# Selecting every fourth batch's source rows on TensorE in the third edge stage, and scaling the messages on ScalarE

**Trace summary.** The page is one execution under the profiler, slowest core; times in us unless marked ns, Lnnn a source line. Parts: engine busy times, 40 slices in busy tenths (PEclk is TensorE's granted clock), DMA queues, the critical chain, the costliest instruction groups (busy, mean ns, idle before and its releaser), DMA issues. The chain is left out here.

```text
span 6651.0 us, 98345 instructions
## 1 busy us (share of the span) xinstructions
PE 4545.3 (68%) x27820; PEld 2993.9 (45%) x27820; DVE 4006.7 (60%) x7260; ACT 1885.1 (28%) x6315; POOL 3324.2 (50%) x3146
## 2 busy tenths in 40 slices
PE   3777777777777666676555555553777777739998
PEld 2333333333334333333345455553444444418997
DVE  4455444454545666666555555554676666688997
ACT  1333333333333000000133333331000000016775
POOL 3433333333331655555366666663566666615554
PEclk7888787878888888888667777776999998969999
DMA  2222222222221111111111111111343434411111
GB/s 80 55 54 56 52 53 52 53 51 52 53 56 32 39 39 38 39 38 36 22 31 32 32 33 32 33 32 36 106 110 107 110 107 119 112 53 48 50 48 34
DMA packets 491031, 368.29 MB, mean 55 GB/s; under 512 B 348138, under 2 KB 383995, under 8 KB 490963
## 3 DMA queue, kind: packets, MB, share of 16 engines
q1 hardware_dynamic: 387027, 274.59, 14.6%
q0 software_dynamic: 96960, 86.66, 7.3%
q10 hardware_dynamic: 6976, 6.23, 0.3%
HBM read 331.61 MB, written 35.49 MB: 55 GB/s over the span
## 5 line engine op out<-in xcount | busy, mean ns | idle before, releaser
L983 POOL DMA_INDIRECT edge_src_rows<-table_wh,edge_gather_idx x806 | 781.5, 970 | 1172.0 <-DVE edge_small L1102 928.1
L1012 PE MATMUL edge_sums_ps<-edge_onehot_src,edge_halves 128*128 128x512 bf16 x4840 | 1040.8, 360 | 303.1 <-issue 295.1
L866 POOL DMA_INDIRECT edge3a_src_rows<-table_h,edge3a_gather_idx x808 | 762.2, 943 | 556.9 <-issue 274.2
L866 POOL DMA_INDIRECT table_cat<-table_hn,table_gather_idx x792 | 772.9, 976 | 451.3 <-issue 339.9
L1881 PE MATMUL edge3a_z_ps<-Wz,edge3a_both_ends_t 128*128 128x396 f32 x1616 | 693.7, 578 | 366.1 <-DVE edge3a_terms L1974 328.6
L1088 DVE TENSOR_SCALAR edge_onehot_src<-layer_node_row,edge_src_col,edge_magnitude 128x1568 bf16<-128x1568 f16 x605 | 413.0, 683 | 844.2 <-remote 584.4
L1386 POOL DMA_INDIRECT edge_src_rows<-table_h,edge_gather_idx x608 | 610.8, 1005 | 546.2 <-issue 183.7
L1012 PEld LDWEIGHTS edge_sums_ps<-edge_onehot_src,edge_halves 128*128 128x128 f16 x4840 | 427.1, 104 | 859.4 <-issue 519.4
L1881 PEld LDWEIGHTS edge3a_z_ps<-Wz,edge3a_both_ends_t 128*128 128x128 f32 x1616 | 332.4, 216 | 670.1 <-DVE edge3a_terms L1974 374.1
L1974 DVE SCALAR_TENSOR_TENSOR edge3a_terms<-edge3a_z_ps,att_z 128x792 f32<-128x792 f32 x404 | 385.8, 978 | 405.2 <-DMA edge_edge_attr<-in_ea 237.5
L1654 PE MATMUL edge_msg_ps<-rR,edge_cat_t 64*128 64x128 f32 x1616 | 208.0, 432 | 546.1 <-issue 389.6
(11 more groups left out here) (342 smaller groups left out, 8022.1 us busy)
## 6 DMA issues: line engine op xcount, KB each, us to landing
edge_dst_row<-in_dst_row SPq DMA_DIRECT2D x102, 512.0 KB
edge3a_dst_row<-in_dst_row SPq DMA_DIRECT2D x102, 512.0 KB
edge_window<-table_wh SPq DMA_DIRECT2D x816, 32.5 KB
edge3a_window<-table_h SPq DMA_DIRECT2D x816, 32.0 KB
edge_edge_attr<-in_ea SPq DMA_DIRECT2D x101, 256.0 KB
kept_rows<-edge3a_src_rows SPq DMA_DIRECT2D x101, 256.0 KB
edge3b_src_rows<-kept_rows SPq DMA_DIRECT2D x101, 256.0 KB
edge_edge_attr<-in_ea SPq DMA_DIRECT2D x101, 128.0 KB
```

What stands on the lines that cost most here:

```text
L866: nc.gpsimd.indirect_dma_start(self.slot(b, j), None, self.table[:, :], bass.IndirectOffsetOnAxis(ap=self.idx[b][:, j:j + 1], axis=0)).the ...
L983: nc.gpsimd.indirect_dma_start(g[q][:, j, :], None, k.t_wh[:, :], bass.IndirectOffsetOnAxis(ap=idx[q][:, j:j + 1], axis=0)).then_inc(gathe ...
L1012: mm = pe.matmul(acc[:, i, 0:w], halves[q][:, j, a, :, :].rearrange("p h d -> p (h d)"), hot[:, o:o + w], start=first and a == 0, stop=False)
```

**Timings so far.**

| | before |
|---|---|
| median of 3 runs | 6664.2 us (6650.1 to 6680.7) |
| the profiled execution's own time | 6653.2 us |
| its span | 6651.0 us |
| granted clock of TensorE over the span | 0.819 |
| granted clock, 3500 to 4500 us (third edge stage) | 0.72 |
| granted clock, 5900 to 6600 us (last edge stage) | 0.92 |
| busy in 3500 to 4500 us: PE, DVE, ACT, POOL | 547.8, 529.3, 370.8, 634.1 us |
| additions of the third edge stage, first and last start | 3354.3 and 4544.7 us |

**Reference program.**

```python
N, E = 3125, 103125 (edges with the loops)
def _mlp(x, ln_w, ln_b, W, b):
    h = _layer_norm(x, ln_w, ln_b)
    h = h @ W.T + b
    return jax.nn.leaky_relu(h, 0.01)
hn = _mlp(node_z, node_ln_w, node_ln_b, node_W, node_b)
he = _mlp(edge_z, edge_ln_w, edge_ln_b, edge_W, edge_b)
msg = jnp.concatenate([hn[src], he], axis=-1)
emb_edge = _mlp(msg, red_ln_w, red_ln_b, red_W, red_b)
...
msg_sum = jax.ops.segment_sum(emb_edge, dst, num_segments=n_nodes) + emb_local
z = msg_sum / (deg + 1.0)[:, None]
```

**Patch.** VectorE builds, for every fourth batch, one-hots of the source number within its half of the node table (13 blocks of 128 nodes, each 128x1024 in f16), four or five of them between the additions of three of the four batches. TensorE multiplies them with the table, split into a high and a low f16 part for each half, the first 512 edges behind the message matmuls of the batch before (`choose(m, 0)`), the others ahead of the fourth batch's transposes (`choose(m, 1)`). VectorE masks the half that the node is not in (`take`), and TensorE brings the parts together in PSUM with the transposes, which become products with the identity (`both_parts`). GpSimd gathers only the other three batches. The inverse deviation is now taken ahead of the additions, and ScalarE multiplies the messages by it with eight activations behind its copy of the transposes. Ahead of the stage the table is loaded, scaled by a power of two and split; the setup stores three more tables of source numbers.

```diff
 class Gather:
     def load(self, sp, t, h, q, m):
         b = 2 * q + h
+        if b >= self.buffers:
+            return
...
     def gather(self, nc, pool, t, h, q, m, kept=None):
         b = 2 * q + h
+        if b >= self.buffers:
+            return
...
 def edge2(nc, k, cat, ga, catTp_ready):      # TensorE
+                def choose(m, a):
+                    for b in range(HALVED):
+                        if a == 0:
+                            pe.wait_ge(hot_ready, HALVED * m + b + 1)
+                        mm = pe.matmul(by_bank, parts[:, b, :, :, :].rearrange("p s c d -> p (s c d)"),
+                                       ring[b][:, a * 512:(a + 1) * 512], start=(b == 0), stop=(b == HALVED - 1))
...
+                def both_parts(b):
+                    for a in (0, 1):
+                        pe.matmul(by_bank, back[:, a, :], rowsT[:, a * 512:(a + 1) * 512], start=(a == 0), stop=False)
+                    for i in range(B // 2):
+                        mm = pe.matmul(catTp[:, i, :], cat[b][:, i, :, :].rearrange("p a d -> p (a d)"), k.ident[:, :],
+                                       start=False, stop=(i == B // 2 - 1))
+                    mm.then_inc(catTp_ready, 1)
...
-                        pe.wait_ge(ga.gathered[b], B * 16 * (m + 1))
+                        if b == TAKEN:
+                            pe.wait_ge(taken, 2 * m + 1)
+                            choose(m, 1)
+                        else:
+                            pe.wait_ge(ga.gathered[b], B * 16 * (m + 1))
...
+                        if b == TAKEN:
+                            pe.wait_ge(taken, 2 * m + 2)
+                            both_parts(b)
...
                         mm.then_inc(rp_ready, 1)
+                        if b == TAKEN - 1:
+                            if isinstance(t, int) and t == 1:
+                                pe.wait_ge(parts_ready, 1)
+                            choose(m, 0)
...
                                                                    # ScalarE
+                def scaled(n):
+                    act.wait_ge(inv2, n)
+                    wait_past(act, u_b, n - 1)
+                    for j in range(B):
+                        a = act.activation(u[:, j, :], rp[:, j, 0:D], ACT.Copy, scale=st[:, 5, j:j + 1])
+                    a.then_inc(u_sc, 1)
...
                         act.activation(catT[:, :, :], catTp[:, :, :], ACT.Copy).then_inc(catT_ready, 1)
+                        if not (first and h == 0):
+                            scaled(n - 1)
...
                                                                    # VectorE
+                def hot(m, b):
+                    if b == 0:
+                        dve.wait_ge(half_loaded, 16 * (m + 1))
+                    wait_past(dve, hot_used, HALVED * (m - 1) + b + 1)
+                    dve.tensor_scalar(ring[b][:, :], half[:, :], node_no[:, b:b + 1], None,
+                                      ALU.is_equal).then_inc(hot_ready, 1)
+
+                def take(m, a):
+                    if a == 0:
+                        dve.wait_ge(side_loaded, 32 * (m + 1))
+                        dve.wait_ge(chosen, m + 1)
+                    else:
+                        dve.wait_ge(hot_used, HALVED * (m + 1))
+                    cols = slice(a * 512, (a + 1) * 512)
+                    dve.tensor_tensor(rowsT[:, cols], by_bank, side[:, cols], ALU.mult).then_inc(taken, 1)
...
                 def message(n, h):
-                    dve.wait_ge(std2_ready, n)
-                    dve.reciprocal(st[:, 5, :], st[:, 4, :]).then_inc(inv2, 1)
-                    dve.wait_ge(inv2, n)
-                    dve.tensor_tensor(u[:, :, :], rp[:, :, 0:D], over(st[:, 5, :], D),
-                                      ALU.mult).then_inc(u_sc, 1)
                     dve.wait_ge(u_sc, n)
...
-                def add(n, h, t):
+                def add(n, h, t, m=0, hots=range(0)):
                     dve.wait_ge(sums_ready, n)
-                    accumulate(nc, dve, k, sums, D + 1, t, h, n, added)
+                    for j, base in enumerate(window_starts(nc, k, DVE, t, h)):
+                        dve.wait_ge(added[j - 2], n if j != 1 else n + 1)
+                        acc = k.acc[j % 2][0:D + 1, bass.ds(base, P)]
+                        dve.tensor_tensor(acc, acc, sums[0:D + 1, j, :], ALU.add).then_inc(added[j], 1)
+                        if j < len(hots):
+                            hot(m, hots[j])
+
+                def due(t, m, b):
+                    if b == 2 or not live_group(t, m, b):
+                        return range(0)
+                    return {TAKEN: range(0, 4), 0: range(4, 9), 1: range(9, HALVED)}[b]
...
+                        n, b = 2 * t + h + 1, 2 * q + h
+                        edge_row(n, b)
                         if not (first and h == 0):
                             onehot(dve, k, oh[1 - h][:, :, :], t - 1 + h, 1 - h, row).then_inc(oh_ready, 1)
+                            inverse(n - 1)
+                        if b == TAKEN:
+                            take(m, 0)
                         if not first:
-                            add(n - 2, h, t - 1)
+                            add(n - 2, h, t - 1, m + (b == TAKEN), due(t, m, b))
...
+                        if b == TAKEN:
+                            take(m, 1)
                         if not (first and h == 0):
                             message(n - 1, 1 - h)
```

More of the change, by code:

```diff
@@ L42 @@
 GROUPS = -(-USED // (2 * GROUP)) * 2
+TAKEN = GROUP - 1
 NB = -(-(N + P) // P)
 NPAD = NB * P
+HALVED = NB // 2
+LOWER = HALVED * P
 PB = 2 * B
@@ L164, in behind_one, with live_group @@
     return (t, 1, q, m) if h == 0 else (t + 1, 0, 1 - q, m + q)
+def live_group(t, m, b):
+    return not isinstance(t, int) or GROUP * (m + (b == TAKEN)) + TAKEN < USED
 def rounds(b):
@@ L223, in setup @@
         run_h = c.sb("src_run_h", [P, TILES], F16)
+        half_h = c.sb("src_in_half", [P, TILES], F16)
+        side_h = c.sb("src_side", [P, 2, TILES], F16)
+        half_ready = c.sem("src_halves_ready")
         w1 = c.sb("adj_v", [P, TILES])
@@ L267, in _ @@
                              ).then_inc(run_stored, 16)
-                sp.wait_ge(run_stored, 16)
+                sp.wait_ge(half_ready, 3)
+                sp.dma_start(k.t_half.rearrange("n e -> (n e)").rearrange("(p e) -> p e", p=P), half_h[:, :]
+                             ).then_inc(run_stored, 16)
+                for i in (0, 1):
+                    sp.dma_start(k.t_side[i].rearrange("n e -> (n e)").rearrange("(p e) -> p e", p=P), side_h[:, i, :]
+                                 ).then_inc(run_stored, 16)
+                sp.wait_ge(run_stored, 64)
                 sp.wait_ge(loaded, 16 * (len(loads) + len(blocks)))
@@ L335, in _ @@
                 step(dve.tensor_tensor(w1[:, :], w1[:, :], dst_f[:, :], ALU.mult))
+                dve.tensor_scalar(side_h[:, 0, :], run_i[:, :], float(LOWER), None, ALU.is_lt).then_inc(half_ready, 1)
+                dve.tensor_scalar(side_h[:, 1, :], run_i[:, :], float(LOWER), None, ALU.is_ge).then_inc(half_ready, 1)
+                dve.wait_ge(half_ready, 2)
+                dve.scalar_tensor_tensor(half_h[:, :], side_h[:, 1, :], -float(LOWER), run_i[:, :], ALU.mult,
+                                         ALU.add).then_inc(half_ready, 1)
                 dve.wait_ge(soft_ready, 2)
@@ L839, with __init__ @@
 class Gather:
-    def __init__(self, c, k, table, slot, free):
-        self.k, self.table, self.slot, self.free = k, table, slot, free
+    def __init__(self, c, k, table, slot, free, buffers=4):
+        self.k, self.table, self.slot, self.free, self.buffers = k, table, slot, free, buffers
         self.idx = [c.sb(f"gather_idx{b}", [P, B], I32) for b in range(4)]
@@ L1256, in _ @@
                                 ).then_inc(copied, 1)
[L1259 to L1266, removed]
 def run_marks(dve, k, ids, src, loop, turn, counts_t, carry_t, carry, ps, step, loaded, ready, turned, carry_ready, carried):
@@ L1583, in edge2 @@
         fixed = c.ps("constants_ps", [P, 512])
+        ring = [c.sb(f"onehot_src{b}", [P, ROWS], F16) for b in range(HALVED)]
+        half = c.sb("src_in_half", [P, ROWS], F16)
+        side = c.sb("src_side", [P, ROWS], F16)
+        rowsT = c.sb("src_rows_t", [P, ROWS], F16)
+        hn = c.sb("node_rows", [P, 2, HALVED, HALF])
+        parts = c.sb("node_parts", [P, HALVED, 2, 2, HALF], F16)
+        back = c.sb("parts_to_rows", [P, 2, P], BF16)
+        sum4 = c.sb("sum_of_parts", [P, HALF])
+        node_no = c.sb("node_no", [P, HALVED])
+        ones = c.sb("ones", [1, P])
+        most = c.sb("largest", [P, 4])
+        prep, hn_loaded, abs_ready, most_ready, most_turned, power_ready, power_spread, scaled_ready, high_ready, parts_ready = c.sems(
+            "prep_step", "node_rows_loaded", "magnitudes_ready", "largest_ready", "largest_in_psum", "power_ready",
+            "power_in_psum", "scaled_ready", "high_parts_ready", "parts_ready")
```

(108 more changed lines are left out.)

2 lines of the change are left out of this document (1 added, 1 removed).

**Estimate beforehand.** It took a TensorE and VectorE cycle as the bound: 58.8 us against 49.2 a group, times 25 groups 240 us, plus some 12 for preparation, less 60 for the clock, giving 6850 us, between 6700 and 6950.

**Outcome.** Run time went up by 1.4%.

| | before | after |
|---|---|---|
| median (8 runs each, same chip) | 6666.07 us (6650.12 to 6680.74) | 6762.78 us (6741.20 to 6776.33) |
| ratio | 1 | 1.0143, 95% interval 1.0126 to 1.0159 |
| the profiled execution's own time | 6653.2 us | 6790.7 us |
| its span | 6651.0 us | 6788.9 us |
| third edge stage, first to last ScalarE copy of the turned rows | 1234.1 us | 1337.6 us |

The kernel became slower by 97 us. The two profiled executions lie further apart than the medians (138 us): the stage itself is 103.5 us longer and its preparation 6.9 us (table stored to first copy, 41.1 to 47.9 us); the stages ahead of it, 19.5 us longer in this execution, and those behind it, 8 us longer, weren't pursued.

The account below looks back on a forecast made before the run.

Parts of the forecast that it names:

- the cycle it was added up from: Third edge stage: a loop through TensorE and VectorE, not GpSimd, sets the pace, 12.3 us a batch, 49.2 for four.
- GpSimd is no limit; a quarter of the gathers less frees nothing: Third edge stage: GpSimd gathers four batches ahead and rests until a buffer comes free; fewer gathers free nothing on the cycle.
- The sum of 12.3 us: One batch before the change: 6.74 us from sums to copy, addition starting at 7.50 and taking 1.76, multiplication 0.69, message matmuls 2.08.
- Scaling on ScalarE: 0.9 us less a batch: Multiplication moved from behind VectorE's addition to eight ScalarE activations of 0.245 us: about 11.4 us a batch, 0.9 less.
- Four periods of a group: Four batches after the change: 12.9 us with five one-hots, 12.4 with four, 15.1 and 18.4; 58.8 against 49.2.
- Thirteen selections before the sums of the third batch: 3.7 us: Third batch of a group: thirteen selections at 0.285 us stand before its sums, 11.4 + 3.7 = 15.1 us.
- The fourth batch: take, one-hots, second take, products, copy: Fourth batch: additions, four one-hots and second take (11.8 us), products estimated at 2.0, copy, scaling and matmuls: 18.4 us.
- A higher clock gives 60 us: Third edge stage: denser TensorE work raises the granted clock a little from 0.72, taking 60 us off.
- the rival: Clock rises to 0.92, saving 194 us; one-hots hidden in VectorE's waits save some 100; about 6620 us; chance of faster 0.13.
- Preparation: 12 us: Ahead of the third edge stage: preparing the table's parts adds some 12 us.

**Why the prediction was right in its direction, and wrong in its reasons.**

Forecast was 6850 us (6700 to 6950), slower with 0.80; measured 6762.8, slower by 1.4%. The loss comes from the scaling on ScalarE: with the multiplication back on VectorE and the selection kept, the kernel took 6730.5 us against 6725.4 of before on the same chip (ratio 1.0011); with the scaling and no selection it took 6744.5 (1.0031). The main cause that the selection gains nothing is that TensorE's results are signalled late while gathers are in flight, so the selected batch cannot use the time that its missing gathers free. VectorE's additions, and the second take behind them, begin only when the gathers that GpSimd issues behind the previous batch's copy have landed, and from the first take to ScalarE's copy some 7 us more pass. So the interval from that copy to the selected batch's grew from 12.24 to 22.70 us, while the one behind it, the only one without gathers, shrank only from 12.26 to 7.50 us (19.80 and 5.00 us with the selection alone). That the range held the measured time is luck: the cycle it was added up from did not set the pace, and its errors have both signs.

- *GpSimd is no limit; a quarter of the gathers less frees nothing.* This step failed, and it is the one everything else rested on. Eight gathers, from first issue to landing, made the 12.26 us of a batch; with six of eight the kernel took 6464.1 us instead of 6725.4, with none 6224.0. GpSimd's busy share, 63%, hid it: of the rest, 2.1 us a batch are the 0.30 us between its gathers, and 2.3 us the wait for the last transfer and the signal behind it. The sum of 12.3 us out of TensorE's and VectorE's rows came out right because it took 6.74 us from sums to copy as work, of which 3.49 us (4016.91, the transposes' modelled end, to the copy at 4020.40) were waiting. The prediction explained that gap away with the words that the end "is modelled". The Trainium skill ("Perfetto Trace Analysis", on the Tensor Engine instruction) does say that TensorE's end time is estimated from the instruction's size. Here model and start of the copy agree within 0.04 us where no gather is in flight (4038.47 and 4038.51 in the kernel after), so a gap of microseconds comes with the gathers and not with the model alone.
- *Scaling on ScalarE: 0.9 us less a batch.* Wrong sign. Alone it gave a ratio of 1.0031, with a median interval of 12.43 us. In the group of four of the changed kernel it costs 3.7 us (54.2 against 50.4 with VectorE's multiplication). Into the batch behind the selected one it costs 2.5 us, 1.7 of them because the message matmuls follow the copy by 2.39 us instead of 0.65. Into the selected batch it costs 2.9 us, mainly because in 13 of 22 groups GpSimd goes on to the next gathers with a pause of 0.3 to 1.6 us, and TensorE's edge part, which the first take waits for through VectorE, is then signalled 5 to 14 us behind the copy; with one wait on GpSimd that keeps a pause of 2.2 us, 1.5 of the 2.9 us came back and the ratio was 1.0106. In the other two intervals it gains 1.6 us.
- *Four periods of a group, from the start of one batch's sums to the next's: 12.9, 12.4, 15.1 and 18.4 us, together 58.8.* Measured so, they are 9.1, 12.1, 17.7 and 15.2, together 54.2 (means of 22 groups). The first, with five one-hots between the additions, was most mis-sized: no gather delays the signals behind the selected batch, and the additions start 4.1 us behind the start of the sums (4034.77 to 4038.89) where 7.5 were taken. These 3.8 us are most of why the loss came out half as large as forecast.
- *Thirteen selections before the sums of the third batch: 3.7 us.* They took 4.8 us in the interval shown, but are no cost: with 2 of 13 blocks selected the third period fell to 11.9 us and the fourth rose to 20.6, and the kernel took 6766.3 us, no less. They run while the signals are held anyway.
- *The fourth batch: take, one-hots, second take, products, copy.* The serial chain was named well, but what it waits for was not: its first take starts 12.2 us behind the copy of the batch before, at the landing, in 8 of 22 groups, and 14.6 to 19.1 us behind it in the 13 groups with the short pause.
- *A higher clock gives 60 us; by the rival 194, at 0.92.* The granted clock rose from 0.72 to 0.77 in 3500 to 4500 us. What it gave back isn't separable; TensorE's faster work inside a held batch ends at the same landing.
- *Preparation: 12 us.* 6.9 measured.

Open: 2.0 of the 3.7 us a group that scaling and selection cost together remain after the wait, and no run takes them apart further.

**What to carry to other kernels.**

When a consumer starts well after its producer's recorded end, look at what else ends just before it starts: a gap that closes a fixed time after the last gather (2.4 to 2.8 us here, median 2.46) points to the gathers, not to an error of the model. Test it by taking some of the gathers away before pricing anything else: one run with six of eight would have shown 2.7 us a batch. Moving work to an idle engine gains only where that work's chain sets the pace; here it lengthened the intervals that nothing else held.

**What was not expected of the hardware.**

- TensorE's results are signalled late while indirect gathers of GpSimd are in flight. By the semaphore events of the kernel before, the sums' signal comes 3.4 us (median of 95) after their modelled end and the transposes' 3.1 us; without gathers, 0.01 to 0.02 us (all 101 batches of the last edge stage, and the same stage in the kernel without gathers). The copy behind the transposes starts 2.46 us (median) after the last gather's issue, and a gather lands 2.08 us after its issue. Not always does a signal wait for the whole batch: in the kernel after, the transposes' came before the last gathers had landed in the 13 of 22 groups with the short pause. The Trainium skill ("DMA: Bandwidth & Descriptors", on the anatomy of a DMA on the gpsimd path) gives about 2.0 us plus the bytes' time for a DMA of that path; the trace agrees, with 2.08 us for 16 KB. No run here tells why a signal of TensorE waits for it, or whether the matmuls themselves are late.
- Not every signal is held: that of the message matmuls passed within 0.08 us (median of 94 with gathers in flight) in the kernel before. It is not the kind of matmul that decides: with six gathers of eight the same signal came 3.9 us late (median of 97). What does was not tried.
- A wait added on GpSimd made the changed kernel faster (6735.65 against 6762.78 us, with before at 6664.18 and 6666.07 beside them; the ratios' intervals overlap at their ends), because it keeps the gathers from starting ahead of a signal that they would hold.
